# Two more waits in an embedding bag's DMA issue: scatters held to two in flight, and every fourth gather held for all ahead of it

### What is the reference?

```
B, F, V, L, E = (512, 32, 12500, 20, 64)
flat = tables.reshape(F * V, E)
offs = jnp.arange(F)[None, :, None] * V
emb = flat[ids + offs]                                  # ids (B, F, L), drawn from 0..V-1
mask = (jnp.arange(L) < lengths[..., None])             # lengths (B, F), drawn from 0..20
pooled = jnp.einsum('bfle,bfl->bfe', emb, mask)
return jnp.nan_to_num(pooled.reshape(B, F * E))
```

### Which lines change?

The scatters get a second semaphore, and scatter t waits until scatter t-2 has landed. In a tile, gathers 4, 8, 12 and 16 also wait for the landing of the gathers of the other parity issued so far, and so for all ahead of them in the tile.

```diff
+DRAIN = 4
@@
-        records_out = sem("records_out")
+        records_out = [sem(f"records_out{x}") for x in range(2)]
@@
                 for t in range(k * G, (k + 1) * G):
+
+                    if t > 1:
+                        pool.wait_ge(records_out[t % 2], 16 * (t // 2))
                     nc.gpsimd.indirect_dma_start(
                         out=sorted_records, out_offset=bass.IndirectOffsetOnAxis(ap=rank[:, t:t + 1], axis=0),
-                        in_=records[:, t, :], in_offset=None).then_inc(records_out, 16)
-            pool.wait_ge(records_out, 16 * TILES)
+                        in_=records[:, t, :], in_offset=None).then_inc(records_out[t % 2], 16)
+            for x in range(2):
+                pool.wait_ge(records_out[x], 16 * (TILES // 2))
@@
                         x = turn(l)
                         if l > 1:
                             pool.wait_ge(rows_in[k][x], landed[x] + 16 * sum(turn(i) == x for i in range(l)))
+                            pool.sem_inc(fill_begun, 1)
+                        if l and l % DRAIN == 0:
+                            pool.wait_ge(rows_in[k][1 - x], landed[1 - x] + 16 * sum(turn(i) != x for i in range(l)))
                             pool.sem_inc(fill_begun, 1)
                         nc.gpsimd.indirect_dma_start(
```

### Where does the old version spend its time?

The page is one execution under the profiler, slowest core; times in us unless marked ns, Lnnn a source line. Parts: engine busy times, 40 slices in busy tenths (PEclk is TensorE's granted clock), DMA queues, the critical chain, the costliest instruction groups (busy, mean ns, idle before and its releaser), DMA issues.

```text
span 1191.7 us, 31751 instructions
## 1 busy us (share of the span) xinstructions
PE 1091.1 (92%) x10873; PEld 958.6 (80%) x10873; DVE 992.8 (83%) x2692; ACT 829.1 (70%) x1233; POOL 547.3 (46%) x519
## 2 busy tenths in 40 slices
PE   3599999999999999899896699899898699999996
PEld 1388888888888888788786588788787688888886
DVE  9978798989999999699794789799896799788780
ACT  3478778787787877678584578577686578778780
POOL 4865565554655645555555554554655631000000
PEclk9999999999999999999898799899999899999998
DMA  5423325335354352434333243424143222313210
GB/s 198 169 65 89 107 59 146 112 104 152 85 145 125 94 161 65 133 99 117 118 94 103 86 126 88 141 73 145 40 109 83 65 63 71 92 27 101 66 51 5
DMA packets 63916, 118.38 MB, mean 99 GB/s; under 512 B 30120, under 2 KB 31742, under 8 KB 63840
## 3 DMA queue, kind: packets, MB, share of 16 engines
q1 hardware_dynamic: 46608, 102.19, 27.5%
q0 software_dynamic: 16032, 15.00, 6.5%
q10 hardware_dynamic: 1200, 0.50, 0.2%
HBM read 87.19 MB, written 4.62 MB: 77 GB/s over the span
## 4 chain that ended last, share of the span: by engine, by line
DMA 35%; issue 21%; PE 20%; POOL 9%; POOLq 6%; ACT 1%; DVE 0%; DVEq 0%
DMA rows<-tables,row_now 35%; PE sums L525 14%; POOL rows L427 8%; PE pairs L515 4%; POOLq L417 3%; POOLq L416 2%; PE rest L543 1%; POOL out_gathered L437 1%; POOLq L422 1%; POOLq L425 1%; ACT table L482 0%; POOLq L426 0%; DVE gathered L800 0%; DMA out_gathered<-gathered,place_now 0%; ACT counts L470 0%
## 5 line engine op out<-in xcount | busy, mean ns | idle before, releaser
L525 PE MATMUL sums<-table,counts 128*128 128x192 bf16 x8624 | 896.4, 249 | 0.0
L470 ACT ACTIVATE counts<-pairs 128x588 int16<-128x588 f32 (+1 forms) x968 | 619.4, 650 | 307.9 <-PE pairs L515 302.5
L525 PEld LDWEIGHTS sums<-table,counts 128*128 128x128 fp8e3 x8624 | 766.1, 97 | 51.9 <-issue 0.2
L427 POOL DMA_INDIRECT rows<-tables,row_now x413 | 451.7, 1094 | 388.8 <-DMA rows<-tables,row_now 231.6
L742 DVE TENSOR_SCALAR onehot_j<-ramp,j_of,worth 128x296 bf16<-128x296 f16 x1848 | 539.5, 354 | 0.0
L515 PE MATMUL pairs<-onehot_j,onehot_p 128*128 128x294 bf16 x1892 | 403.8, 293 | 79.4 <-DVE onehot_j L742 63.2
L515 PEld LDWEIGHTS pairs<-onehot_j,onehot_p 128*128 128x128 bf16 x1892 | 176.3, 97 | 144.2 <-DVE onehot_j L742 63.8
L740 DVE TENSOR_TENSOR onehot_p<-ramp,p_of 128x768 bf16<-128x768 f16 x308 | 169.1, 549 | 108.8 <-PE pairs L515 103.6
L800 DVE TENSOR_REDUCE gathered<-rows 128x64 f32<-128x1280 f32 x40 | 94.1, 2353 | 56.4 <-issue 56.4
L543 PE MATMUL rest<-table,minus_eye 128*128 128x448 bf16 x352 | 100.4, 366 | 3.9 <-ACT rest L478 1.8
L482 ACT ACTIVATE table<-rest 128x896 f32<-128x896 f32 x88 | 80.8, 918 | 15.8 <-PE rest L543 7.4
(11 more groups left out here) (68 smaller groups left out, 79.8 us busy)
## 6 DMA issues: line engine op xcount, KB each, us to landing
table<-tables SPq DMA_DIRECT2D x154, 448.0 KB, 3.5
rows<-zeros SPq DMA_DIRECT2D x40, 640.0 KB
rows<-tables,row_now POOLq DMA_INDIRECT x413, 2.6
out_counted<-pooled SPq DMA_DIRECT2D x132, 21.0 KB
rows<-lookup_ids SPq DMA_DIRECT2D x1, 903.0 KB, 8.0
rows<-lookup_lengths SPq DMA_DIRECT2D x1, 903.0 KB, 9.7
out_counted<-pooled SPq DMA_DIRECT2D x44, 1.0 KB
sorted_records<-records,rank POOLq DMA_INDIRECT x40
```

The source lines that it names most:

```text
L427: nc.gpsimd.indirect_dma_start(out=rows[:, k, l * E:(l + 1) * E], out_offset=None, in_=table_rows, in_offset=bass.IndirectOffsetOnAxis(ap= ...
L470: nc.scalar.activation(dst, src, ACT.Copy).then_inc(counts_saved, 1)
L525: last = nc.tensor.matmul(sums[h][:, k * PARTS * E:(k + 1) * PARTS * E], counts[h][:, j, :, k], parts[:, :, j, :, 1], start=(j == 0 and k ...
```

### How long did it take before?

| | before |
|---|---|
| time, median of 3 runs | 1192.4 us (1189.08 to 1194.26) |
| time of the profiled execution | 1193.86 us |
| its span | 1191.7 us |
| PE busy | 1091.1 us (92%) |
| DVE busy | 992.8 us (83%) |
| ACT busy | 829.1 us (70%) |
| POOL busy | 547.3 us (46%) |
| gathers, L427 | 413, 1094 ns each, from 85.2 us; the last starts at 964.4 us |
| idle ahead of the gathers | 388.8 us |
| scatters, L402 | 40, 1152 ns each, 17.0 to 74.0 us |
| wait for the last scatters, ahead of L408 | 1.4 us |
| stores of pooled tiles, L437 | 40, 1084 ns each |
| mean granted TensorE clock | 0.975 |

### What did the forecast say?

GpSimd was taken to set the pace where the change acts. Added waits 101 + scatters 8 - store slack 14 = 95 us, of which the last tile may hide 12, gave 1275 to 1287 us; forecast 1281 us, range 1235 to 1320.

### Faster or slower?

New time over old: 1.0812, so slower.

The change made the kernel slower: 1288.79 us (1281.3 to 1292.37, 10 runs) against 1193.14 us (1184.69 to 1196.65, 10 runs) for the kernel before. The ratio is 1.0812, with a 95% interval from 1.0778 to 1.0845. The profiled execution has a span of 1288.6 us; before it had 1191.7.

What follows compares the result with a forecast made beforehand.

Steps and rivals of the forecast that it cites:

- GpSimd sets the pace, and VectorE's standstills hand its delay on: From 85 to 965 us GpSimd's 413 gathers set the pace; VectorE stood still for missing tiles, up to 20.8 us.
- 78 waits of 1.3 us each, 101 us: Gathers 4, 8, 12 and 16 of each tile wait for their neighbour: 78 waits, 1.3 us each, 101 us.
- The scatters cost 8 us: Scatters ahead of the gathers, waiting for the second before, cost 8 us, for those that meet table loads.
- The store of pooled tiles takes up the first 14 us: GpSimd's first store of pooled tiles waited 13.9 us for VectorE, which takes up the first 14 us of delay.
- The last tile hides up to 12 us: The last tile waited for its place in VectorE's order, which may hide up to 12 us of the 95.
- The strongest way to the other side: Gathers meeting fewer others in the queue land sooner by the wait's cost; about 1192 us; within 0.5% had chance 0.06.
- both landings come together: Neighbouring gathers land at once, as behind a burst of table loads; about 1192 us; within 0.5% had chance 0.06.

### Why was the prediction right, and where its terms were off?

The change added 78 waits to the chain of gathers on GpSimd, each for the landing of the gather just ahead of it, and that is the main cause of the loss: with those waits alone the kernel went from 1190.8 to 1281.4 us, and with the whole change in place, but the waits of the gathers set so that they find nothing new to wait for, it took 1206.3 us. The prediction was slower, 1281 us in a range of 1235 to 1320 us; measured were 1288.8 us against 1193.1. Its terms were less exact than its sum.

- **GpSimd sets the pace, and VectorE's standstills hand its delay on.** Right in the path, wrong in what VectorE stood still for. The prediction took it for tiles that weren't there. But VectorE's last wait before the change ended at 929.30 us, for a tile whose last gather had started at 901.71 us. It ended 3.5 us after the last of four stores of pooled tiles had started, which GpSimd issues behind the gathers of that tile and of the next one; the addition writes over what these stores read. That holds for all of VectorE's 56.4 us ahead of additions before, and for 138.1 of 157.3 us with the change. As the stores stand in GpSimd's order behind the gathers, they came later by what the gathers had lost, 96.8 us at the last of these waits. In the changed kernel VectorE's last addition of a tile begins 96.8 us later (1076.95 against 980.15 us), the span is 96.9 us longer, and the work behind the addition still takes 211.6 us. With all added waits kept, but VectorE's additions spread over the whole loop, VectorE stood still ahead of none of them and the kernel took 1134.5 us, less than the 1178.5 us of the kernel before beside it. So the busy share of GpSimd, 46% before, said nothing of its weight: it was short of time between transfers, not of work.
- **78 waits of 1.3 us each, 101 us.** The number was right and the price somewhat high. From the first gather to the last it took 966.0 us instead of 879.2, which is 1.11 us for each wait, and doing it at every second gather cost 1.15 us for each of 98 more. The forecast supposed that gathers leave in pairs 1.3 us apart, and that the wait shifts a pair. Before, starts within a tile came about 2 us apart on average, and only a third of them within 1.5 us. The gather with the added wait then waits 1.73 us longer (its idle time goes from 0.93 to 2.66 us), and the next one, which finds all landed, gives back 0.74 us. The DMA page of the Trainium skill (DMA: Bandwidth & Descriptors, section "Anatomy of one DMA — SWDGE (gpsimd) path") states a fixed cost of about 2.0 us for a DMA issued by GpSimd, most of it the confirmation that the last byte has landed. The traces show somewhat more, 2.5 to 2.7 us from issue to landing for 32 KB, with no added wait, with one at every fourth gather and with one at every second; how it divides, no run here shows. A wait for the neighbour exposes about that much: the 2.66 us above.
- **The scatters cost 8 us.** Too little: the first gather starts 14.4 us later. The forecast took the landing time of the last scatter, 2.4 us after its start, for all, and reckoned that scatters 1.3 us apart almost never meet the wait for the second before. They waited 14.1 us in nine waits, 9.3 us of it in three that fell together with eight fills of zeros, which had the DMA engines at a share of 1.01; the longest took 5.99 us. That the fills held them up is read from this, as no run left the fills out. With the pacing alone the kernel took 1202.2 us against 1190.8.
- **The store of pooled tiles takes up the first 14 us.** This step failed. The forecast took GpSimd's one wait of 13.9 us for VectorE to stand at its first store. In the timeline of the kernel before it stands behind the last gather, ahead of the last four stores:

```profile
969.65 0.96 POOL L437 DMA_INDIRECT out_gathered<-gathered,place_now  x1 [0.31 <-issue]
984.54 1.01 POOL L437 DMA_INDIRECT out_gathered<-gathered,place_now  x1 [13.93 <-DVE gathered L771]
```

There it can take up nothing that the gathers lose. The first group of stores left without a wait. Taking the scatters' pacing out of the changed kernel let the gathers start 12.5 us earlier and made the profiled span 12.6 us shorter (the medians are 7.4 us apart), so most of that delay reached the end. That the sum still fell within 8 us of the measured one is chance: 14 us too much credit and 6 us too little for the scatters, against 14 us too much for the gathers.
- **The last tile hides up to 12 us.** Partly, and the last two tiles did: the last gather starts 101.2 us later and the last addition 96.8 us, so 4.4 us were hidden. VectorE's last wait is for the stores ahead of the last two tiles' gathers, and behind it the additions stand at fixed places, 50.9 us to the last one in both kernels. The four added waits in these two tiles, at 1.1 us each, cost nothing.
- **The strongest way to the other side**, a drained queue that answers faster, did not show: issue to landing was 2.6 us before, 2.5 us with the change, 2.7 us with the gathers' added waits alone, and 2.5 us with a wait at every second gather. Nor did both landings come together, as the wait behind the neighbour was 1.73 us longer on average.

### What carries over to other kernels?

A wait that leaves an issuing engine with nothing in flight exposes a transfer's latency each time (here 2.5 us for 32 KB, of which 1.1 us came on top of what was waited for anyway); count those waits and multiply by the gap that they add, not by the busy time of the issue. Whether that reaches the end is read from the consumer: an engine 46% busy paced the kernel, since VectorE came to a tile every 20 us or so where it did not wait, and GpSimd made one in 22 to 24. When a producer is late by a known pace, moving the consumer's fixed places apart can win back more than its lateness cost: here one tuple changed turned 8% slower into 4% faster. Look up, too, which of several waits at one place ends last: here VectorE stood still for the stores that free its output buffer, not for its input, so that more output buffers, or stores issued ahead of the next gathers, may be a second way to it; no run tried them. And before a single long wait is counted as slack, look up where in the timeline it stands.

### What was unexpected of the hardware?

TensorE's granted clock fell with its standstills. Its mean was 0.975 before, 0.943 with the change, 0.908 with a wait at every second gather and 0.987 with the additions spread out. Around PE's longest wait in the changed kernel (29.1 us, ended at 739.4 us) the windows show 0.68 of the full 2.4 GHz, so part of the stretch at 1.2 GHz, and 1.00 behind the last addition (columns as in the windows above):

```profile
720.00:760.00 40.00, 20.53 (x178) 17.57 (x179) 21.55 (x56) 14.73 (x22) 21.20 (x21) 0.68 0.24 69
1076.00:1136.00 60.00, 59.42 (x609) 52.93 (x607) 50.46 (x142) 47.13 (x70) 4.97 (x4) 1.00 0.28 81
```

This cost little here: PE was busy 6.9 us more than before in all, in a kernel 97 us longer, and the tail behind the last addition kept its length.
